# Expert tiles of a state-space and mixture-of-experts kernel: where two biases are added, how a normalisation is split over the engines, and how table numbers are loaded

## The diff under test

- The residual x comes into the scatter's buffer `a_yst` by an add on GpSimd, from `a_xb` and a difference `a_dbe` of be2 and the attention's constant. Before, SyncE loaded it from memory and be2 was added in the expert stage.
- b2 is stored behind b1 in `w1x` and comes to a pair with its first weights. One GpSimd add per pair takes it from there.
- The powers of a pair's first variance and the last pair's second variance are taken together (128x4). GpSimd's scatter lags four pairs instead of two.
- The last normalisation of a pair moves from VectorE to ScalarE, with a small `shift` from VectorE.
- Table numbers are loaded four at a time; the rows have six buffers instead of four.
- The table of first rows is computed with fewer operations. g2 and be2 are loaded with the attention weights.

```diff
-
-            def stage_x(i, k, q2):
-
-                if not (isinstance(q2, int) and q2 == 0):
-                    sp.wait_ge(s_sc4[k], 16 * G * q2)
-                sp.dma_start(yst[:, k, :, DM:2 * DM],
-                             x1_d[bass.ds(i * G, G)].rearrange("g p d -> p g d")).then_inc(s_xr[k], 16)
 
...
-            for i in range(NQ - 3, NQ):
-                stage_x(i, i % 2, i // 2)
-            sp.dma_start(b2b[:].rearrange("p e f -> p (e f)"),
-                         b2.rearrange("(o e) f -> o (e f)", o=1).broadcast_to([P, b2.shape[0] * b2.shape[1]])).then_inc(s_ew, 16)
+            sp.dma_start(w1x[:, :, B2:B2 + DM],
+                         b2.rearrange("(o e) f -> o e f", o=1).broadcast_to([P, E, DM])).then_inc(s_ew, 16)
 
 
             sp.dma_start(ysort_d[SPARE:SPARE + (NT - NG) * P, :].rearrange("(t p) d -> p t d", p=P),
                          zero[:].unsqueeze(1).to_broadcast([P, NT - NG, ROW])).then_inc(s_pad, 16)
             sp.wait_ge(s_row, 1)
-            for e in range(E // 2):
-                zero_padding(sp, e)
+            zero_padding(sp, mybir.EngineType.SP, 0)
             sp.wait_ge(s_pad, 16 * (E + 1))
 
...
             pool.wait_ge(s_cc, 3)
+            pool.wait_ge(s_w, 16 * NW)
+            nc.gpsimd.tensor_tensor(dbe[:], be2b[:], cstb[:], ALU.subtract).then_inc(s_mk, 1)
+            pool.wait_ge(s_mk, 5 + 2 * S)
 
             def step(i, k, q2, first, second, third, fourth):
+                if third:
+                    if not (isinstance(i, int) and i < 4):
+                        pool.wait_ge(s_sc4[k], 16 * G * (q2 - 1))
+                    nc.gpsimd.tensor_tensor(yst[:, k, :, DM:2 * DM], xb[:, k], dbe[:].unsqueeze(1).to_broadcast([P, G, DM]),
+                                            ALU.add).then_inc(s_xr, 1)
                 if first:
+                    wait_if(pool, s_xr, i, 1, -1)
                     pool.wait_ge(s_xg[k], 16 * q2 + 16)
                     wait_if(pool, s_out, i, 1, -1)
                     nc.gpsimd.tensor_tensor(xb[:, k], xg[:, k], cstb[:].unsqueeze(1).to_broadcast([P, G, DM]),
...
-                    pool.wait_ge(s_xr[1 - k], 16 * (q2 - 1 + k))
+                    pool.wait_ge(s_xr, i - 2)
...
-        def zero_padding(eng, e):
-            r = eng.value_load(pad_i[0:1, e:e + 1], min_val=0, max_val=SPARE - P)
-            eng.dma_start(ysort_d[bass.ds(r, P), :], zero[:]).then_inc(s_pad, 16)
+        def zero_padding(eng, engine, e):
+            _, first_rows = nc.values_load_multi_w_load_instructions(pad_i[0:1, e:e + E // 2], engines=[engine], min_val=0,
+                                                                     max_val=SPARE - P)
+            for r in first_rows:
+                eng.dma_start(ysort_d[bass.ds(r, P), :], zero[:]).then_inc(s_pad, 16)
...
-            link(nc.vector.tensor_tensor(base[:], ntc[:], nt[:], ALU.subtract))
+            link(nc.vector.tensor_scalar(nt[:, E - 1:E], ntc[:, E - 2:E - 1], -1.0, float(NG), ALU.mult, ALU.add))
+            link(nc.vector.tensor_scalar(jump[:], nt[:], -float(P), float(CAP), ALU.mult, ALU.add))
             each = [P, NT, E]
 
             link(nc.vector.tensor_tensor(ended[:], ntc[:].unsqueeze(1).to_broadcast(each),
                                          tl[:].unsqueeze(2).to_broadcast(each), ALU.is_le))
-
-
-            link(nc.vector.tensor_tensor(begun[:], base[:].unsqueeze(1).to_broadcast(each),
-                                         tl[:].unsqueeze(2).to_broadcast(each), ALU.is_le))
-            link(nc.vector.tensor_tensor(begun[:], begun[:], ended[:], ALU.subtract))
-            link(nc.vector.scalar_tensor_tensor(w[:], base[:], -float(P), erow[:], ALU.mult, ALU.add))
-            link(nc.vector.tensor_scalar(w[:], w[:], -float(SPARE - P * NG), None, ALU.add))
-            link(nc.vector.tensor_tensor(begun[:], begun[:], w[:].unsqueeze(1).to_broadcast(each), ALU.mult))
-            link(nc.vector.tensor_reduce(trow[:], begun[:], AX.X, ALU.add))
-            link(nc.vector.scalar_tensor_tensor(trow[:], tl[:], float(P), trow[:], ALU.mult, ALU.add))
-            link(nc.vector.tensor_scalar(trow[:], trow[:], float(SPARE - P * NG), None, ALU.add))
-            nc.vector.tensor_copy(trow_i[:], trow[:]).then_inc(s_row, 1)
-
-            link(nc.vector.tensor_reduce(eid[:], ended[:], AX.X, ALU.add))
-            link(nc.vector.tensor_scalar(eid[:], eid[:], float(E - 1), None, ALU.min))
+            link(nc.vector.tensor_tensor(moved[:], ended[:], jump[:].unsqueeze(1).to_broadcast(each), ALU.mult))
+            link(nc.vector.tensor_reduce(trow[:], moved[:], AX.X, ALU.add))
+            nc.vector.scalar_tensor_tensor(trow_i[:], tl[:], float(P), trow[:], ALU.mult, ALU.add).then_inc(s_row, 1)
+
+            link(nc.vector.tensor_reduce(eid[:], ended[:, :, 0:E - 1], AX.X, ALU.add))
             nc.vector.tensor_copy(eid_i[:], eid[:]).then_inc(s_eid, 1)
 
...
-            def load(n):
-                q = n % LQ
-                rs = [sp.value_load(trow_i[0:1, 2 * n + k:2 * n + k + 1], min_val=0,
-                                    max_val=SPARE + (NT - NG - 1) * P) for k in range(2)]
-                es = [expert(sp, n, k) for k in range(2)]
-                if n >= LQ:
-                    sp.wait_ge(s_ty, n - LQ + 1)
-                    sp.wait_ge(s_yb, 2 * (n - LQ) + 2)
-                    sp.wait_ge(s_xb, n - LQ + 1)
-                    sp.wait_ge(s_ix, n - LQ + 1)
+            def load(n, rs_of, es):
+                if n >= RL:
+                    sp.wait_ge(s_ty, n - RL + 1)
+                    sp.wait_ge(s_yb, n - RL + 1)
+                    sp.wait_ge(s_ix, n - RL + 1)
+                    sp.wait_ge(s_rb, n - RL + 1)
                 for k in range(2):
-                    sp.dma_start(rows[:, q, k], ysort_d[bass.ds(rs[k], P), :]).then_inc(s_rl[q], 16)
+                    sp.dma_start(rows[:, n % RL, k], ysort_d[bass.ds(rs_of[k], P), :]).then_inc(s_rl[n % RL], 16)
                 if n >= LQ:
                     sp.wait_ge(s_h, 2 * (n - LQ) + 2)
                     sp.wait_ge(s_hc, 2 * NB * (n - LQ) + 2 * NB)
+                    sp.wait_ge(s_yb, n - LQ + 1)
                 for k in range(2):
-                    sp.dma_start(w1s[:, q, k], w1x[:, bass.ds(es[k], 1)].rearrange("p o f -> p (o f)")).then_inc(s_wl[q], 16)
-
-            for n in range(NTP):
-                load(n)
+                    sp.dma_start(w1s[:, n % LQ, k],
+                                 w1x[:, bass.ds(es[k], 1)].rearrange("p o f -> p (o f)")).then_inc(s_wl[n % LQ], 16)
+
+            for n in range(0, NTP, 2):
+                starts = two_pairs(trow_i, n, mybir.EngineType.SP, SPARE + (NT - NG - 1) * P)
+                es = two_pairs(eid_i, n, mybir.EngineType.SP, E - 1)
+                for m in range(2):
+                    load(n + m, starts[2 * m:2 * m + 2], es[2 * m:2 * m + 2])
 
         @block.gpsimd
         def _(pool):
             nc.gpsimd.memset(mhalf[:], -0.5).then_inc(s_k, 1)
...
-            def add_biases(n):
-                par = n % 2
-                q = n % LQ
-                es = [expert(pool, n, k) for k in range(2)]
-                pool.wait_ge(s_rl[q], loaded(n))
+            nc.gpsimd.memset(ve[:], 1.0).then_inc(s_k, 1)
+            pool.wait_ge(s_k, 2)
+
+            def add_bias(n):
+                pool.wait_ge(s_rl[n % RL], rows_loaded(n))
+                pool.wait_ge(s_wl[n % LQ], w1_loaded(n))
                 if n >= 2:
                     pool.wait_ge(s_ra, n - 1)
-                for k, e in enumerate(es):
-                    nc.gpsimd.tensor_tensor(yb[:, par, k], rows[:, q, k, 0:DM],
-                                            b2b[:, bass.ds(e, 1)].rearrange("p o f -> p (o f)"), ALU.add).then_inc(s_yb, 1)
+                nc.gpsimd.tensor_tensor(yb[:, n % 2], rows[:, n % RL, :, 0:DM], w1s[:, n % LQ, :, B2:B2 + DM],
+                                        ALU.add).then_inc(s_yb, 1)
+
+            def rstd(n):
+                pool.wait_ge(s_ve, 2 * n + 1 if n < NTP else 2 * NTP)
                 if n >= 2:
                     pool.wait_ge(s_rb, n - 1)
-                nc.gpsimd.tensor_tensor(xb[:, par], rows[:, q, :, DM:2 * DM],
-                                        be2b[:].unsqueeze(1).to_broadcast([P, 2, DM]), ALU.add).then_inc(s_xb, 1)
+                if n >= 3:
+                    pool.wait_ge(s_fo, 2 * n - 4)
+                nc.gpsimd.tensor_tensor(rs[:, n % 2], ve[:], mhalf[:], ALU.pow).then_inc(s_rs, 1)
 
             def scatter(n):
                 q = n % LQ
...
-            for n in range(NTP + 2):
+            for n in range(NTP + 4):
                 if n < NTP:
-                    add_biases(n)
-                if 1 <= n <= NTP:
-                    pool.wait_ge(s_vea, n)
-                    if n >= 2:
-                        pool.wait_ge(s_rb, n - 1)
-                    nc.gpsimd.tensor_tensor(rsa[:], vea[:], mhalf[:], ALU.pow).then_inc(s_rsa, 1)
-                if n >= 2:
```

(213 more changed lines are left out.)

13 lines of the change are left out of this document (2 added, 11 removed).

## The computation

```python
x = L0_attn_x
x = _layernorm(x + _L0_attn_ref(x, ...), axis=-1)     # a selective state-space layer
x = _layernorm(x + _L0_ffn_ref(x, ...), axis=-1)
...
def _layer_norm(x, g, b):
    mu = jnp.mean(x, axis=-1, keepdims=True)
    var = jnp.mean(jnp.square(x - mu), axis=-1, keepdims=True)
    return (x - mu) * jax.lax.rsqrt(var + EPS) * g + b
...
def _moe(x, Wg, W1, b1, W2, b2):                      # D 128, DF 512, E 8
    xf = x.reshape(S * B, D)
    idx = jnp.argmax(xf @ Wg.T, axis=-1)
    out = jnp.zeros_like(xf)
    for e in range(E):
        m = (idx == e)[:, None].astype(xf.dtype)
        h = jax.nn.relu(xf @ W1[e] + b1[e])
        out = out + m * (h @ W2[e] + b2[e])
    return out.reshape(S, B, D)
y = _layer_norm(x + _mha(x, Wqkv, bqkv, Wo, bo), g1, be1)
z = _layer_norm(y + _moe(y, Wg, W1, b1, W2, b2), g2, be2)
return z
```

## Baseline

| what | value |
|---|---|
| median of 3 runs | 958.53 us (957.82 to 958.91) |
| time of the profiled execution | 960.48 us |
| span in its profile | 958.8 us |
| busy: TensorE matmul, VectorE, ScalarE, GpSimd | 71%, 74%, 43%, 67% |
| granted TensorE clock, mean | 0.854 of full |
| attention steps: first and last copy of y for the scatter | 636.6 and 800.3 us |
| expert stage: first instruction, first transpose | 814.94 and 820.94 us |
| expert stage: last scatter ends | 953.82 us |

### Its profile

The page is one execution under the profiler, slowest core; times in us unless marked ns, Lnnn a source line. Parts: engine busy times, 40 slices in busy tenths (PEclk is TensorE's granted clock), DMA queues, the critical chain, the costliest instruction groups (busy, mean ns, idle before and its releaser), DMA issues. The chain is left out here.

```text
span 958.8 us, 12722 instructions
## 1 busy us (share of the span) xinstructions
PE 678.9 (71%) x2817; PEld 404.0 (42%) x2817; DVE 713.9 (74%) x1396; ACT 412.4 (43%) x792; POOL 644.4 (67%) x487
## 2 busy tenths in 40 slices
PE   3585887877876958967865784788688871478770
PEld 1231334324324314333332232577577760467670
DVE  5599998898896996996987971266666755187885
ACT  2666572482573563653734431133333320344440
POOL 3689797695894994985985982224444443188886
PEclk9799998998998997988977987587987765699995
DMA  5434353343352432441532401202222215445430
GB/s 151 178 110 138 128 168 120 120 135 132 105 171 88 142 138 83 154 165 64 170 135 87 158 5 33 61 17 59 74 66 66 72 56 161 138 152 182 157 123 12
DMA packets 63774, 107.28 MB, mean 112 GB/s; under 512 B 13080, under 2 KB 37990, under 8 KB 63730
## 3 DMA queue, kind: packets, MB, share of 16 engines
q1 hardware_dynamic: 60338, 99.90, 32.3%
q0 software_dynamic: 2816, 6.37, 1.9%
q10 hardware_dynamic: 576, 0.53, 0.2%
HBM read 85.09 MB, written 11.63 MB: 101 GB/s over the span
## 5 line engine op out<-in xcount | busy, mean ns | idle before, releaser
L345 POOL TENSOR_TENSOR hc<-hb,cR 128x1024 f32<-128x1024 f32 x128 | 298.9, 2357 | 37.3 <-DVE hb L614 35.5
L720 PE MATMUL pY<-hc,ident 128*128 128x512 f32 x512 | 260.5, 644 | 70.9 <-POOL hc L345 69.5
L451 ACT ACTIVATE pA<-delta,aneg 128x512 f32 (+1 forms) x256 | 173.5, 690 | 140.4 <-DVE hb L614 129.2
L720 PEld LDWEIGHTS pY<-hc,ident 128*128 128x128 f32 x512 | 97.4, 201 | 229.3 <-POOL hc L345 130.5
L614 DVE TENSOR_TENSOR_SCAN hb<-pA,bt 128x512 f32<-128x512 f32 x144 | 168.3, 1210 | 13.7 <-DVE bt L604 7.6
L338 POOL TENSOR_TENSOR btp<-dtu,bR 128x1024 f32<-128x1024 f32 x56 | 132.0, 2356 | 54.7 <-ACT dtu L417 54.7
L614 DVE TENSOR_TENSOR_SCAN hb<-pA,btp 128x512 f32<-128x512 f32 x112 | 129.9, 1201 | 5.3 <-ACT pA L451 5.2
L604 DVE TENSOR_TENSOR bt<-pU,bR 128x1024 f32<-128x1024 f32 x72 | 86.9, 1207 | 11.5 <-ACT dtu L417 11.5
L679 PE MATMUL pre<-xnT,wtap 128*128 (+1 forms) x128 | 71.1, 710 | 20.5 <-DVE zs L548 17.3
L1094 POOL DMA_INDIRECT ysort<-a_yst,a_pidx x32 | 32.2, 1008 | 55.0 <-DVE a_pidx L1211 43.8
L679 PEld LDWEIGHTS pre<-xnT,wtap 128*128 128x128 f32 x128 | 28.3, 226 | 61.4 <-issue 59.9
(11 more groups left out here) (202 smaller groups left out, 1170.5 us busy)
## 6 DMA issues: line engine op xcount, KB each, us to landing
bR<-bc_rows SPq DMA_DIRECT2D x64, 512.0 KB, 4.6
cR<-bc_rows SPq DMA_DIRECT2D x64, 512.0 KB, 3.8
m_w1s<-w1x SPq DMA_DIRECT2D x40, 258.0 KB
m_rows<-ysort SPq DMA_DIRECT2D x40, 130.0 KB, 2.1
x_grouped<-x SPq DMA_DIRECT2D x64, 32.0 KB, 1.9
a_xg<-x_grouped SPq DMA_DIRECT2D x16, 128.0 KB, 2.3
w1x<-in_L_ffn_W SPq DMA_DIRECT2D x8, 256.0 KB, 2.9
w<-in_L_ffn_W SPq DMA_DIRECT2D x8, 256.0 KB, 3.1
```

The lines of the kernel that those rows point to most:

```text
L345: nc.gpsimd.tensor_tensor(hc[:, n % HCB], hb[:, n % 4], cR[:, n // 2 % RQ, n % 2].unsqueeze(1).to_broadcast([P, H, L]), ALU.mult).then_inc ...
L451: nc.scalar.activation(pA[:, h], at(delta, i, off=h * L), ACT.Exp, scale=aneg[:, h, n:n + 1]).then_inc(s_a, 1)
L720: mm = nc.tensor.matmul(pY[:, h], ident[:], hc[:, n % HCB, h], start=(n == 0), stop=False)
```

## On the chip

Run time went up by 3.1%.

The changed kernel takes 988.01 us (986.6 to 989.14, 4 runs) against 958.61 us before; the ratio is 1.0307 (95% interval 1.0289 to 1.0325). It is slower by 29.4 us where 8.5 us less were forecast. The span in its profile is 984.9 us, 26.1 us more than before.

The account below looks back on a forecast made before the run. Three places, each bound differently: GpSimd's list before VectorE's power in attention, SyncE's queue between, VectorE and GpSimd waiting for each other in experts. 12.5 - 3.5 - 5 - 16 + 3.5 = -8.5, so 950 us; range 941 to 960.

Parts of the forecast that it names:

- the pair would take 4.8 us, 16 us less in the stage: Expert loop: VectorE and GpSimd lose work, the chain left is about 4.8 us instead of about 5.7; 19 pairs give -16.
- The attention term, +12.5 us: Attention loop: the residual's add waits for the scatter's landing, so the power comes 1.0 us later in 12 to 13 steps.
- Earlier start, -3.5 us: Between attention and experts: b2 and zeros go out earlier, padding writes need fewer number loads, tables lose six operations: -3.5 us.
- faster filling, -5 us: Start of the expert stage: loading four table numbers at once and dropping two weight loads fills the pipeline sooner: -5 us.
- The tail, +3.5 us: End of the kernel: scatters lag four pairs, three of 2.4 us each follow the last power instead of one: +3.5 us.
- The way to the slower side: Expert loop gains only 0.25 us a pair while attention pays in full: about 961 us; chance of slower 0.17.

## Looking back

### Why the forecast of 950 us was wrong

**The main cause.** The kernel is slower because the change makes two engines wait for a scatter that GpSimd has only just issued: VectorE in the expert stage and GpSimd itself in attention. In the expert stage the final scatter lags four pairs and the row numbers have four buffers, so VectorE waits 29.2 us in 16 pairs; with eight buffers alone the kernel takes 961.5 us instead of 988.0, with a lag of three alone 961.0. In attention GpSimd now waits for its scatter to land before it adds the residual; with that add kept and only the wait taken away (and the residual left out of the output) the kernel takes 972.1 us. With both causes removed (and be2 left out of the output) it takes 943.4 us, 1.7% less than before the change.

**The step that failed: the pair would take 4.8 us, 16 us less in the stage.** The forecast took the chain from the first sum over power, shift and second sum, 4.8 us, and compared it with TensorE's 4.4 us. The whole of this chain was sized rightly: with eight buffers a pair takes 4.79 us. Its parts were not quite, as two neighbouring pairs of that kernel show in the timeline:

```profile
936.01 0.42 DVE L1606 TENSOR_TENSOR m_ra<-m_pO,m_yb 128x256 f32<-128x256 f32 x1
...
937.89 1.07 POOL L1565 TENSOR_TENSOR m_rs<-m_ve,m_mhalf 128x4 f32<-128x4 f32 x1 [0.44 <-DVE m_ve L1601]
...
939.15 0.62 DVE L1634 SCALAR_TENSOR_TENSOR m_rb<-m_rg,m_rs,m_rows 128x128 f32<-128x128 f32 x2
...
940.79 0.42 DVE L1606 TENSOR_TENSOR m_ra<-m_pO,m_yb 128x256 f32<-128x256 f32 x1
```

From the sum to the power it is 1.88 us (forecast 1.54), from there to the second sum 1.26 (1.4), and on to the next pair 1.64 (1.8); that these errors cancel is luck. What failed is that the list of what a pair must wait for was not complete. It named the new lag of four pairs only as a cost of the tail, and never held it against the four buffers that VectorE fills with row numbers. The wait stands unchanged in the code, so the diff shows it only as moved text. Before, it waited for a scatter of two pairs earlier in GpSimd's list, which had landed; after, for the one just issued. A pair rose to 6.12 us on average. That is 7.5 us more in the stage instead of 16 us less, and 23.5 of the 34.6 us by which the forecast of the span was off.

**The attention term, +12.5 us: right in its mechanism, too small.** The forecast said that the add would wait for the landing, that add and constant would follow it, and that the power would come 1.0 us later in 12 to 13 steps. VectorE's wait for that power, in the windows between the first and the last reciprocal, before and then after:

```profile
DVE a_yn L1281 <- POOL a_rs L1078: 12.5, 15, 0.8
```

```profile
DVE a_yn L1284 <- POOL a_rs L1082: 24.8, 15, 4.7
```

That is 12.3 us more where 12.5 were forecast, but this match is partly luck. Nine of the 15 waits grew by 0.6 to 0.8 us each, 6.1 us together. Two grew to 3.27 and 4.67 us, 6.3 us more together, because GpSimd stood 2.75 and 4.72 us for a landing; the others stayed. The longer of the two in the timeline, with what SyncE's queue had sent out shortly before, and one stretch in between. The last view gives start and end, length, busy time (instructions) of TensorE's matmuls, its weight loads, VectorE, ScalarE and GpSimd, then granted clock, DMA share and GB/s:

```profile
771.36 0.40 SPq L1034 DMA_DIRECT2D w1x<-in_L_ffn_b  x1
771.81 0.57 SPq L1038 DMA_DIRECT2D ysort<-zero  x1
...
777.00 0.96 POOL L1098 DMA_INDIRECT ysort<-a_yst,a_pidx  x1 [0.30 <-issue]
...
782.68 0.72 POOL L1072 TENSOR_TENSOR a_yst<-a_xb,a_dbe 128x256 f32<-128x256 f32 x1 [4.72 <-DMA ysort<-a_yst,a_pidx]
```

```profile
776.00:778.00 2.00, 1.97 (x13) 1.56 (x14) 1.97 (x3) 0.74 (x2) 1.65 (x2) 0.50 1.11 353
```

The two transfers are b2 and the megabyte of zeros, and the DMA engines moved 353 GB/s. Since the queue no longer stages the residual, they go out in the middle of attention; before, the zeros went out at 801.22 us, behind the last reciprocal. The forecast booked their earlier start only as a gain. The two kernels with more buffers or a shorter lag, which wait for the same landing, stood 4.6 and 3.7 us at this place. No run moved b2 and the zeros alone, so that they made the landing late is not shown.

The loop grew by 18.3 us. In eight steps in a row, from the 6th to the 13th, it grew by 7.5 us, or 0.94 a step, at the same granted clock; this is the forecast's mechanism at nearly its price. The same view, before and then after:

```profile
671.00:758.90 87.90, 71.91 (x571) 60.23 (x569) 60.49 (x209) 31.54 (x73) 39.43 (x48) 0.86 0.23 72
```

```profile
674.70:770.10 95.40, 73.19 (x573) 60.77 (x571) 62.12 (x209) 32.45 (x73) 44.78 (x56) 0.86 0.18 55
```

The other 10.8 us lie in four steps: 2.4 and 3.1 us in the two with the long landings, and 2.9 and 2.4 us in the step behind each of them. Those last two, before and then after:

```profile
659.90:671.00 11.10, 9.51 (x78) 8.15 (x76) 7.43 (x27) 5.02 (x14) 4.93 (x6) 0.85 0.35 99
770.60:781.70 11.10, 8.22 (x69) 7.18 (x69) 7.57 (x26) 3.10 (x7) 4.93 (x7) 0.81 0.23 72
```

```profile
660.60:674.70 14.10, 12.73 (x68) 11.07 (x69) 7.93 (x27) 3.52 (x8) 5.60 (x7) 0.52 0.09 29
784.90:798.40 13.50, 10.90 (x61) 9.01 (x61) 8.01 (x27) 2.68 (x6) 5.64 (x7) 0.50 0.06 20
```

VectorE waited only 0.7 us longer for the power in the first of them and no longer in the second, but TensorE ran at a granted clock of 0.52 and 0.50, nearly all of it the lower of its two levels, instead of 0.85 and 0.81. Over all 15 steps the mean granted clock was 0.77 instead of 0.81. That these two steps are longer by the clock is read from the rows; no run held the clock fixed. What the runs show is the whole: with the add's wait taken away the loop took 166.3 us, and with the residual loaded by the queue again and no such add 166.0 us.

**Earlier start, -3.5 us, and faster filling, -5 us: the right sign, too large.** They brought 1.3 and 2.4 us. The padding writes do come closer together, but the expert stage starts 5 us after the last of them as it did before. Loading four table numbers at once halves their cost and does not quarter it: between two pairs SyncE spent 2.95 us on four numbers before, and 3.15 us on eight after.

**The tail, +3.5 us: 5.7 us.** The three late pairs of scatters cost about 4.1 us: with eight buffers the stretch from the last sum to the end is 18.9 us against 14.8 us before. The other 1.6 us are one more wait for the row numbers' buffer.

**The way to the slower side** was named for a wrong reason. It said that GpSimd's two scatters and the power could stay in one chain with VectorE, so that a pair would gain only 0.25 us, and came to 961 us. The chain did close through the scatter, but through its landing and a buffer, and a pair became 0.4 us longer.

The Trainium skill, DMA: Bandwidth & Descriptors, section "Anatomy of one DMA — SWDGE (gpsimd) path", says that the fixed cost of a DMA issued by GpSimd is mostly the wait for the confirmed write and not the setup, about 2 us. The trace agrees on the size for the scatters of the expert stage after, from issue to landing. In one pair near the end of the stage (scatter started at 906.69 us, the copy that waits for it at 909.16) 0.97 of 2.47 us was the issue on GpSimd and 1.50 us the wait behind it, so more than half of the time is the wait:

```profile
DMA to landing us min/median/max: 2.1/2.3/3.3
```

### What to carry to other kernels

When a change delays a consumer by some iterations, hold the new lag against the number of buffers of everything that this consumer reads, small index tiles too: if they are equal, the producer waits for the operation just issued, and one iteration less of lag gives the same as more buffers (961.0 and 961.5 us here). Before work is moved onto an engine with idle time, look at what the work must wait for: the same add cost nothing that shows without its wait, and 16 us with it, since everything behind it in that engine's list waited too. Where a change lets large transfers go out earlier, look at whose landing they then run beside. Waits whose text a change leaves alone can still change their meaning, so each one has to be read against the new order of the engine that signals it.

### What was not expected of the hardware

- One power of 128x4 on GpSimd took 1.08 us (median of 21), against 0.75 and 0.74 us (medians of 20) for the two of 128x2 that it replaces. It saves 0.4 us of GpSimd's time per pair, but the first result comes 0.3 us later.
- One load of four table numbers took about twice as long as a load of one: 3.15 us for two of them, 2.95 us for four single ones, with the registers' arithmetic between.
- The granted clock of TensorE in the attention steps was 0.77, 0.70 and 0.73 in the three kernels whose add waits for the landing, and 0.81, 0.83, 0.81 and 0.81 in the four without that wait. The steps with the lowest clock took 188.9 us against 184.2 us in the same attention code. In the kernel after, the two steps at 0.52 and 0.50 came right behind the two in which the scatter landed late.
